# The first stack's copies issued first, and a scores' lead of 24 tiles that grows to 32

**Profiler page.** The page is one execution under the profiler, slowest core; times in us unless marked ns, Lnnn a source line. Parts: engine busy times, 40 slices in busy tenths (PEclk is TensorE's granted clock), DMA queues, the critical chain, the costliest instruction groups (busy, mean ns, idle before and its releaser), DMA issues.

```text
span 896.9 us, 15354 instructions
## 1 busy us (share of the span) xinstructions
PE 811.7 (91%) x4714; PEld 468.7 (52%) x4715; DVE 586.5 (65%) x1483; ACT 495.2 (55%) x1141; POOL 340.9 (38%) x521
## 2 busy tenths in 40 slices
PE   4689999999999999999999984259999999999994
PEld 2233333433434334334334221149999999999993
DVE  1588878878788788788787833653555555555542
ACT  2237677777767767777776673214444444444441
POOL 1302214514515326136043051133555555555532
PEclk9669999999999999999999998559999999999997
DMA  3603224133222232232241263335665656666640
GB/s 90 146 26 89 54 66 125 65 85 90 95 72 71 96 90 54 95 104 63 67 125 65 106 256 140 122 131 200 210 213 216 212 215 225 219 228 218 218 134 0
DMA packets 62209, 114.25 MB, mean 127 GB/s; under 512 B 9727, under 2 KB 48387, under 8 KB 56003
## 3 DMA queue, kind: packets, MB, share of 16 engines
q1 hardware_dynamic: 55433, 97.57, 33.9%
q0 software_dynamic: 4992, 14.43, 4.4%
q10 hardware_dynamic: 1728, 1.57, 0.8%
HBM read 75.39 MB, written 13.50 MB: 99 GB/s over the span
## 4 chain that ended last, share of the span: by engine, by line
PE 84%; DVE 5%; ACT 5%; issue 2%; DMA 1%; POOL 1%; SPq 0%; ACTq 0%; POOLq 0%; DVEq 0%
PE value_bank L492 14%; PE score_bank L478 12%; PE score_bank L660 12%; PE keyed_bank L485 12%; PE value_bank L669 7%; PE keyed_bank L669 7%; PE misc L433 7%; PE keyed_bank L660 4%; PE misc L442 3%; ACT store L831 3%; DVE row_max L1000 2%; PE misc L452 2%; PE misc L428 1%; PE misc L649 1%; PE misc L457 1%
## 5 line engine op out<-in xcount | busy, mean ns | idle before, releaser
L1000 DVE TENSOR_REDUCE row_max<-score_bank 128x1 f32<-128x512 f32 x512 | 335.2, 680 | 85.1 <-PE score_bank L478 82.0
L831 ACT ACTIVATE store<-keyed_bank 128x512 f32<-128x512 f32 x512 | 293.0, 599 | 152.5 <-PE keyed_bank L485 149.8
L478 PE MATMUL score_bank<-store 96*128 96x512 bf16 x512 | 202.5, 398 | 10.0 <-DMA store<-parts 8.4
L485 PE MATMUL keyed_bank<-store 99*128 99x512 bf16 x512 | 195.0, 383 | 7.3 <-ACT store L831 5.7
L880 ACT ACTIVATE rows<-score_bank,values 128x128 f32<-128x128 f32 x236 | 67.3, 368 | 146.7 <-PE score_bank L660 146.7
L478 PEld LDWEIGHTS score_bank<-store 96*128 96x128 bf16 x512 | 50.1, 98 | 165.4 <-DVE row_max L1000 120.0
L492 PE MATMUL value_bank<-store,values 128*32 128x512 f32 x1024 | 135.8, 604 | 0.1
L660 PEld LDWEIGHTS score_bank<-attn,store 128*128 128x128 f32 x944 | 113.1, 194 | 1.9
L660 PE MATMUL score_bank<-attn,store 128*128 128x128 f32 x944 | 113.2, 277 | 0.0
L485 PEld LDWEIGHTS keyed_bank<-store 99*128 99x128 bf16 x512 | 49.6, 98 | 95.0 <-ACT store L831 67.6
L1285 POOL TENSOR_TENSOR parts<-rest,parts 128x512 bf16<-128x512 f32 x32 | 37.0, 1156 | 110.3 <-ACT parts L795 109.2
(11 more groups left out here) (127 smaller groups left out, 921.4 us busy)
## 6 DMA issues: line engine op xcount, KB each, us to landing
store<-w1t SPq DMA_DIRECT2D x39, 1024.0 KB, 4.8
store<-parts SPq DMA_DIRECT2D x180, 128.0 KB, 2.4
rows_dram<-rows SPq DMA_DIRECT2D x8, 1024.0 KB, 4.5
store<-w2t SPq DMA_DIRECT2D x8, 1024.0 KB, 6.7
values<-pack SPq DMA_DIRECT2D x39, 134.0 KB, 2.1
x_in<-x SPq DMA_DIRECT2D x8, 512.0 KB, 3.5
x_res<-x SPq DMA_DIRECT2D x8, 512.0 KB, 3.5
store<-parts ACTq DMA_DIRECT2D x12, 128.0 KB, 3.8
```

What stands on the lines that cost most here:

```text
L478: nc.tensor.matmul(score_bank[bank][:], QS[0:STACK, par, head, t * P:(t + 1) * P], KS[0:STACK, par, head, :], start=True, stop=True).then_ ...
L485: nc.tensor.matmul(keyed_bank[i % 2][:], KS[0:FULL, par, head, t * P:(t + 1) * P], QS[0:FULL, par, head, :], start=True, stop=True).then_i ...
L831: nc.scalar.activation(probs[:, g % 2, j, c, :], keyed_bank[i % 2][:], ACT.Exp).then_inc(s_exp, 1)
L1000: nc.vector.reduce_max(row_max[:, k, i:i + 1], score_bank[score_place(i)[0]][:], AX).then_inc(s_rowmax, 1)
```

**Old kernel.**

| | us |
|---|---|
| median of 3 runs | 897.73 (896.47 to 898.50) |
| profiled execution, its own time | 899.44 |
| its span | 896.9 |
| TensorE matmuls, busy | 811.7 (91%) |
| VectorE, busy | 586.5 (65%) |
| ScalarE, busy | 495.2 (55%) |

**Task.**

```python
q = rope((x @ Wq.T).reshape(B, S, 16, 16)); k = rope(...); v = ...   # x is layer-normalised
scores = einsum('bhqd,bhkd->bhqk', q, k) / sqrt(16)
out = einsum('bhqk,bhkd->bhqd', softmax(scores), v)
x = x + layernorm(out)
x = x + layernorm(ffn(layernorm(x)))      # routed to one of 8 experts
```

**Patch.** The copies of K's first half are issued where the parts become ready: part 0 by ScalarE after the second projection's parts, parts 1 and 2 by SyncE before the second load of x. The copies of K's second half move from ScalarE's to SyncE's queue. Ahead of the first slot 24 score tiles run instead of 32; in the first eight slots one more score per slot is computed, so that the lead is 32 from then on. The transposed maxima of the second unit move from step (0, 3) to step (2, 1) of the first batch, those of the first unit behind tile 17.

```diff
--- before.py
+++ after.py
@@ -72,6 +72,8 @@
 OUT_BANK = (0, 1, 1, 1)
 MAX_BANK = (1, 0, 0, 0)
 X1_STATS_AT = ((10, 1), (10, 2), (10, 3), (11, 0))
+LEAD = 24
+FIRST_MAX_AT = (2, 1)
 X_STATS_AT = ((11, 2), (11, 3), (12, 0), (12, 1))
 AHEAD = 4
 LOOPED = (SLOTS - AHEAD) // RING * RING
@@ -93,6 +95,11 @@
 
 
     eng.wait_ge(sem, value).then_inc(passed, 1)
+
+
+def scored(at):
+
+    return min(16 * UNITS, at + LEAD + min(32 - LEAD, at // TILES))
 
 
 def build(nc, x, wqt, wkt, wvt, cent, cent_t, w1t, pack, w2t, consts, minus_ones, out):
@@ -315,12 +322,12 @@
 
             sp.dma_start(x_res[:], x_tiled[b]).then_inc(s_res, 16)
 
-        def sp_stack(sp, b, par, half, kinds=(0, 1)):
+        def sp_stack(sp, b, par, half, kinds=(0, 1), which=range(MAX_PARTS)):
 
             if not isinstance(b, int) or b > 1:
                 wait_alone(sp, s_keyed, 64 * (b - 1), s_passed)
             for part, made in enumerate((s_part1, s_part2, s_part3)):
-                for kind in kinds:
+                for kind in kinds if part in which else ():
                     stack, order = ((QS, Q_PARTS), (KS, K_PARTS))[kind]
                     job = 2 * half + kind
                     sp.wait_ge(made, 4 * b + job + 1)
@@ -397,8 +404,9 @@
             sp.dma_start(centT[:, :, 0:EXPERTS], cent_t.rearrange("(c p) e -> p c e", p=P)).then_inc(s_const, 16)
             sp.dma_start(KS[STACK:FULL, :, :, :], minus_ones).then_inc(s_const, 16)
             sp_stack(sp, 0, 0, 0, (0,))
+            sp_stack(sp, 0, 0, 0, (1,), (1, 2))
             sp_load_x(sp, 1)
-            sp_stack(sp, 0, 0, 1, (0,))
+            sp_stack(sp, 0, 0, 1)
             sp_max_rows(sp, 0, 0, 0)
             for b in range(BATCHES):
                 sp_batch(sp, b, b % 2, first=(b == 0), last=(b == BATCHES - 1))
@@ -494,28 +502,29 @@
                                         tile_position=(0, 32 * j))
             return last
 
-        def pe_unit_start(pe, b, group, par, scoring):
-
-            v = 4 * b + group
-            pe.wait_ge(s_m_row[group % 2], (2 * b + group // 2 + 1) * 48)
-            if scoring:
-                half_b = b if group < 2 else b + 1
-                pe.wait_ge(s_stack[1 if group < 2 else 0], 192 * (half_b + 1))
+        def pe_scores(pe, at):
+
+            for tile_no in range(scored(at), scored(at + 1)):
+                pe_score_tile(pe, tile_no)
+
+        def pe_score_tile(pe, tile_no):
+
+            v, i = divmod(tile_no, 16)
+            if i == 0 and v % 2 == 0:
+                pe.wait_ge(s_stack[v // 2 % 2], 192 * (v // 4 + 1))
+            pe_score(pe, tile_no, i, v // 4 % 2, v % 4)
 
         def pe_slot(pe, b, par, s, first=False, last=False):
 
 
             g, j = s // 4, s % 4
             u = 4 * b + g
-            scoring = not (last and g >= 2)
-            v_par, v_group = (par, g + 2) if g < 2 else (1 - par, g - 2)
             if j == 0:
-                pe_unit_start(pe, b, g, par, scoring)
+                pe.wait_ge(s_m_row[g % 2], (2 * b + g // 2 + 1) * 48)
             w_par, w_group = (par, g - 1) if g else (1 - par, 3)
             for c in range(TILES):
                 i = TILES * j + c
-                if scoring:
-                    pe_score(pe, 16 * (u + 2) + i, i, v_par, v_group)
+                pe_scores(pe, 64 * b + 4 * s + c)
                 pe_keyed(pe, 16 * u + i, i, par, g)
                 pe_jobs(pe, b, par, s, c, first, last)
 
@@ -549,7 +558,9 @@
                 if b > 1:
                     pe.wait_ge(s_scores, b - 1)
                 pe_normed_t(1)
-            if at == (0, 3):
+            if first and at == FIRST_MAX_AT:
+                pe_max_job(pe, b, 1, 0)
+            if at == (0, 3) and not first:
                 if last:
                     pe.wait_ge(s_attn, 4 * b - 2)
                 else:
@@ -563,12 +574,15 @@
                 pe_out_job(pe, 4 * b - 2, 0)
             if at == (2, 0) and not last:
                 pe.wait_ge(s_nT, 2 * (b + 1) + 2)
-                pe.wait_ge(s_mrest, 4 * b + 2)
+                if not first:
+                    pe.wait_ge(s_mrest, 4 * b + 2)
                 pe_project(1, wq, 0, (0,))
             if at == (2, 3) and not last:
                 pe_project(1, wq, 0, (1,))
             if at == (3, 1) and not last:
-                if not first:
+                if first:
+                    pe.wait_ge(s_mrest, 2)
+                else:
                     pe.wait_ge(s_attn, 4 * b - 1)
                 pe_project(0, wk, 0, (0,))
             if at == (4, 0) and not last:
@@ -701,11 +715,9 @@
             pe_values(1, 0)
             pe.wait_ge(s_rest, 4)
             pe_values(0, 1)
-            for v in range(2):
-                pe.wait_ge(s_stack[0], 192)
-                for i in range(16):
-                    pe_score(pe, 16 * v + i, i, 0, v)
-                if v == 0:
+            for tile_no in range(LEAD):
+                pe_score_tile(pe, tile_no)
+                if tile_no == 17:
                     pe.wait_ge(s_v, 2)
                     pe_max_job(pe, 0, 0, 0)
             for b in range(BATCHES):
@@ -906,11 +918,11 @@
             for job in range(1, 4):
                 act_part(act, 0, job, 1 - job % 2)
                 act_part2(act, 0, job - 1)
+                if job == 1:
+                    sp_stack(act, 0, 0, 0, (1,), (0,))
             act_part2(act, 0, 3)
             for pair in range(2):
                 act_values(act, 0, 0, pair, 1 - pair)
-            for half in range(2):
-                sp_stack(act, 0, 0, half, (1,))
             for t in range(2):
                 act_normed(act, 1, t)
             for s in range(16):
@@ -999,24 +1011,31 @@
             dve.wait_ge(s_score, tile_no + 1)
             nc.vector.reduce_max(row_max[:, k, i:i + 1], score_bank[score_place(i)[0]][:], AX).then_inc(s_rowmax, 1)
 
+        def dve_max_tile(dve, tile_no):
+
+            v, i = divmod(tile_no, 16)
+            if i == 0 and v > 1:
+                dve.wait_ge(s_mT_ps, v - 1)
+            dve_rowmax(dve, tile_no, i, v % 2)
+
         def dve_slot(dve, b, par, s, first=False, last=False):
-            g, j = s // 4, s % 4
-            u = 4 * b + g
-            scoring = not (last and g >= 2)
-            if j == 0 and scoring:
-                dve.wait_ge(s_mT_ps, u + 1)
             for c in range(TILES):
-                if scoring:
-                    dve_rowmax(dve, 16 * (u + 2) + TILES * j + c, TILES * j + c, g % 2)
+                at = 64 * b + 4 * s + c
+                for tile_no in range(scored(at), scored(at + 1)):
+                    dve_max_tile(dve, tile_no)
                 dve_between(dve, b, par, s, c, first, last)
 
         def dve_between(dve, b, par, s, c, first, last):
 
             at = (s, c)
-            if at in MAX_AT and not (last and s == 13):
+            if first and at == (2, 2):
+                dve_max_part(dve, 1, 1, 0)
+            if first and at == (2, 3):
+                dve_max_rest(dve, 1, 1, 0)
+            if at in MAX_AT and not (last and s == 13) and not (first and s == 1):
                 g = s // 4
                 dve_max_part(dve, 4 * b + g + 1, (g + 1) % 2, MAX_BANK[g])
-            if at in MAX_REST_AT and not (last and s == 13):
+            if at in MAX_REST_AT and not (last and s == 13) and not (first and s == 1):
                 g = s // 4
                 dve_max_rest(dve, 4 * b + g + 1, (g + 1) % 2, MAX_BANK[g])
             if at in INV_AT and not (first and s < 8):
@@ -1209,10 +1228,9 @@
             for t in range(TILES):
                 dve_stats(0, t, x_in[:, t, :], s_xst)
             dve_moments(dve, 0, 1, s_xst, s_xmom)
-            for v in range(2):
-                for i in range(16):
-                    dve_rowmax(dve, 16 * v + i, i, v)
-                if v == 0:
+            for tile_no in range(LEAD):
+                dve_max_tile(dve, tile_no)
+                if tile_no == 17:
                     dve_max_part(dve, 0, 0, 0)
                     dve_max_rest(dve, 0, 0, 0)
             for b in range(BATCHES):
```

**Effect.** The kernel needs nearly the same time, 0.39% less.

| | before | changed |
|---|---|---|
| median, us | 897.85 (895.75 to 900.18) | 894.17 (893.09 to 896.16) |
| ratio, 95% interval | | 0.9961 (0.9951 to 0.9971) |
| median, both timed again, us | 897.81 | 893.52 |
| ratio, 95% interval | | 0.9947 (0.9933 to 0.9961) |
| span of the profiled execution, us | 896.9 | 891.2 |

The change makes the kernel faster by 3.7 us, and by 4.3 us where both were timed again. The two traces lie 5.7 us apart.

What follows compares the result with a forecast made beforehand. The prediction took the opening to be bound first by copies, then by VectorE. Its terms, -3.8 - 4.8 + 3.1 = -5.5 us, gave 892.3 us, range 889.8 to 895.3.

Steps and rivals of the forecast that it cites:

- The first score waits for the copies of K: Opening: K copies leave ScalarE's queue only from 27.75 us; first score reduced at 36.79 us; change lands first stack near 30.
- The second load of x, now behind the first stack, becomes the limit: Opening, SyncE's queue: the load leaves near 27 us instead of 23.73, and its statistics precede the first reduction.
- That load lands 3.5 to 5 us after it leaves: Opening: the second x load's statistics then end near 33 us, a gain of 36.8 - 33 = 3.8 us.
- Three copies issued by ScalarE push its later parts back by about 1.4 us: Opening: at 0.67 us per copy, the last K part comes near 26.3 us and the first stack near 30 us.
- Eight tiles less save 4.8 us ahead of the slots: Opening: the lead of 24 takes out 8 tiles at 0.6 us each, 4.8 us.
- About 3 us come back in the first eight slots: First eight slots: TensorE pays at most 8 x 0.39 us, VectorE 8 x 0.68, about half in idle time.
- what spoke against it: Opening and slots: x lands near 36 us, VectorE loses 5.4 against 4.8, slot 4 waits 1.5: 900 us; slower: 0.03.
- Later stages only shift: After the first eight slots: TensorE is about 99% busy, so later stages only move in time.
- the one of the x load: Opening: the sum's term of -3.8 us, from statistics of the second x load ending near 33 us instead of 36.8.
- The lead's two terms: Opening and first eight slots: -4.8 us for eight tiles taken out, +3.1 us for their return.

**Why the prediction was right in direction and too high in size.**

The kernel became faster because the first slot starts sooner, and mainly because K's copies leave sooner: with their new order and the lead kept at 32 tiles it took 894.37 us against 897.75, most of the gain. It gained less than the forecast 5.5 us because the row maxima of the opening now wait for the second load of x, whose statistics VectorE computes ahead of them. From the last projection of q and k in the opening to the first row maximum two traces of the kernel before took 13.3 and 12.5 us, two of the changed kernel 10.7 and 10.9 us: 2.0 us gained by the copies' order, on average. From the first row maximum to the first exponential it was 20.9 before and 15.6 us after: 5.3 us gained, 4.8 of them by the eight tiles less. The first eight slots (the first exponential of slot 0 to that of slot 8) went from 28.7 to 31.9 us on average: 3.2 us lost. From the last slot to the end it was 354.7 and 355.0 us: 0.3 us lost. Sum: -2.0 - 5.3 + 3.2 + 0.3 = -3.8 us, against -3.7 and -4.3 us measured. The 0.3 us at the end, and about 0.2 of the 3.2 us, are not the change's work: TensorE's granted clock stayed at 1.2 GHz somewhat longer there in the two traces of the changed kernel, and without this the sum is near -4.3 us (an estimate). The copies of K landed 0.9 us apart in two traces of the unchanged kernel, so the sum is no finer than that.

Point by point:

- The first score waits for the copies of K, and the new order takes that wait away: right. The first score came 5.1 us behind the last projection instead of 12.7 (27.3 and 36.1 us by the clocks of the traces). The forecast had the first stack land near 30 us; it was there before 27.3, which changed nothing, as x came later.
- The second load of x, now behind the first stack, becomes the limit: right. It left 3.1 us behind the last projection instead of 0.25, so 2.9 us later, where 3.3 were forecast. VectorE waited 5.67 us for it, with the first scores made since 27.3 us. With that load issued ahead of the copies of the second and third part of K's first half the kernel took 891.50 us, 2.0 us less than the changed kernel timed with it, and the row maxima began 7.5 us behind the last projection instead of 10.7 or 10.9.
- That load lands 3.5 to 5 us after it leaves, so that 3.8 us are gained: here the prediction failed. The load took 5.8 us, and the gain was 2.0 us. The trace of before had said so: issued at 23.73 us, its statistics began at 29.38 us, 5.65 us later. With 5.7 us put in for 3.5 to 5, the statistics would have ended near 34.5 us, the gain come out as 2.3 us and the sum as 4.0 us. The shorter figure is that of a load with the DMA engines nearly to itself: the median landing of all eight such loads is 3.5 us, and the next one, at 51.92 us, took 3.5 us while 155 GB/s moved in all, hardly more than its own 0.5 MB. The second one runs amid the copies of the stacks, wherever it stands among them: 5.5 us still with the load issued first. In its 5.8 us in the changed kernel the engines moved 1.27 MB, at 220 GB/s, and the load is 0.5 MB of that. The Trainium skill (DMA: Bandwidth & Descriptors, section "Issuing engines are not separate DMA queues") says that transfers started by different engines run on the same 16 DMA engines and interleave. The trace with the load issued first agrees: during the load 0.25 MB of copies that ScalarE had issued moved beside 1.18 MB of SyncE's queue. In the kernel before only SyncE's transfers moved during the load (5.6 us), and it was slow all the same.
- Three copies issued by ScalarE push its later parts back by about 1.4 us: right, nearly. The third part of K's first half was ready 2.44 us behind the start of the last projection instead of 1.38, so 1.06 us later. The chain of waits of the changed kernel runs through them, and from there to the load of x (start, duration, what):

```profile
20.51 0.18 ACTq L336
20.73 0.61 ACTq L336
21.37 0.64 ACTq L336
22.06 0.08 issue
22.14 0.69 ACT parts L801
22.83 0.53 ACT parts L807
23.36 0.07 issue
23.43 1.17 POOL parts L1303
24.61 0.60 SPq L336
25.22 0.04 issue
25.26 5.76 DMA x_in<-x
```

  ScalarE issues copies for 1.4 us, makes the parts that GpSimd needs for K's third part, SyncE issues that part's copy, and only then the load of x leaves. The load needs none of this data: it stood behind it in the program's order.
- Eight tiles less save 4.8 us ahead of the slots: 5.3 us between the first row maximum and the first exponential. With the lead kept at 32 the same stretch took 20.4 us, 0.5 us less than before, and with the copies issued as before and the shorter lead 15.7 us. So half a microsecond of it goes with the new place of the first unit's maxima (behind tile 17 instead of 15), which both kernels have, and 4.8 us with the eight tiles.
- About 3 us come back in the first eight slots, by VectorE's work and TensorE's: the size was right (3.2 us), in part by luck. TensorE's work was put at 3.1 us at most and VectorE's at about half of 5.4 us. In the first pair of traces TensorE's busy time grew by 2.0 us and its idle time by 1.2 us, from 0.5 to 1.7. Of these 1.7 us, 1.2 are short waits for row maxima and 0.5 a new wait at slot 4 for the second unit's maxima, which the change makes later; the prediction counted that wait only among what spoke against it, at 1.5 us. With the maxima of the eight extra tiles taken over half of their keys VectorE had 1.6 us less to do, and TensorE idled 0.4 to 0.7 us less than in the changed kernel's two traces. So the lead is worth little: with the copies issued as before it took 896.71 us, 1.0 us under before (ratio 0.9988, with an interval that reaches 1).
- Later stages only shift: right from slot 8 to the last slot, 455.9 to 456.0 us in all eight traces. Behind the last slot the traces differ by up to 0.8 us, with the clock.

So the term of the sum that was mis-sized is the one of the x load, 3.8 us where 2.0 were measured. That is about as much as the forecast of 892.3 us lay below the first timing (1.9 us). The lead's two terms, -4.8 and +3.1, came out at -5.3 and +3.2.

What stays open: the new order of the copies alone was timed 3.4 us under before, while its trace, from the last projection on, is 1.9 us shorter than the two of before. About 1 us of the difference is the low clock, which in that trace reached 4.8 us into the slots against 3.1 and 3.5, and lasted longer at the end too (an estimate, at half a microsecond for each). The rest, some 0.4 us, is less than the 0.9 us by which the two traces of before differ up to the first row maximum. Each kernel has one or two traces, so whether the clock comes back at the same moment on average in all of them is not shown. Nor is it shown why the load issued first gains 3.2 us and more ahead of the first row maximum in its trace and 2.0 us in the timing.

**What to carry to other kernels.**

When a wait is taken away, look up what else the next engine in line must do first, and take its length from the row in the same crowded stretch, not from a median over quiet ones. A load that needs nothing from its neighbours should not stand behind copies that wait for data: moving that load ahead of them by one line took the changed kernel from 893.52 to 891.50 us. Work moved out of an opening that VectorE limits into a stage that TensorE fills is paid again there, at TensorE's price and with new waits: of 5.3 us saved ahead of the slots 3.2 came back in them. Before a microsecond between two traces is called the change's, compare the moments at which the granted clock rises in both.

**What the runs showed of the hardware.**

The moment at which TensorE's granted clock rises from 1.2 to 2.4 GHz is not the kernel's alone. In the opening, two traces of the unchanged kernel show 19.9 and 18.8 us, with the projections' weight loads at 0.34 us up to there and 0.19 us from there on; two of the changed kernel show 17.9 and 19.6 us. The Trainium skill (TensorE: Matmul & The Clock Gate, section "What you observe") says that this transition moves by 500 ns either way from run to run. The 1.1 us between the traces of the kernel before are about that; the 1.7 us between those of the changed kernel are more.

The clock had fallen again at 30.1 us in the kernel before, while TensorE waited for the first scores' copies, and at 31.5 us in the changed one, while it waited for row maxima. It rose 2.2 to 4.8 us behind the first exponential in the eight traces. Up to there TensorE was busy without a gap in the slots, and each further microsecond at 1.2 GHz made them about half a microsecond longer: with 32 tiles ahead they took 28.6, 28.8 and 29.4 us for 3.1, 3.5 and 4.8 us of low clock.

In all eight traces the second load of x (512 KB) took 5.2 to 6.0 us, amid the stacks' copies, and the other seven 3.2 to 4.1 us each. Differences of a microsecond between two traces are therefore read between events behind the clock's rise, and with the moment of the next rise beside them.
